# Three of eight groups weighed on GpSimd, and the high half of an operand sent earlier

## What was changed

Group 6 joins groups 0 and 3 in AWAY. The sums over nodes on VectorE are cut and ordered anew: groups 7, 3, 6 and 0 alone, 1 with 2 and 4 with 5. The first half's `yhi` rows are sent as soon as `yhi` exists, its `ylo` rows when `ylo` exists. Behind the last pass stand one more weighing on GpSimd and one more relu on ScalarE.

```diff
-AWAY = [0, 3]
+AWAY = [0, 3, 6]
 NEAR = [s for s in range(GROUPS) if s not in AWAY]
 
-SUMS = {1: [(-1, [6, 7])], 2: [(-1, [3])], 4: [(0, [1, 2])], 5: [(0, [0])], 7: [(0, [4, 5])]}
+SUMS = {1: [(-1, [7]), (-1, [3])], 3: [(-1, [6])], 4: [(0, [1, 2])], 5: [(0, [0])], 7: [(0, [4, 5])]}
...
-            def load_y(half):
+            def load_y(half, parts):
-                for k, part in enumerate((yhi, yhi, ylo, ylo)):
+                for k, part in parts:
                     sp.dma_start(yt[CIN * STACK * k:CIN * STACK * (k + 1), half * YPAD:half * YPAD + GROUP],
                                  part[half * CIN * HALF:(half + 1) * CIN * HALF, :]).then_inc(yt_in[half], 16)
+            high = ((0, yhi), (1, yhi))
+            low = ((2, ylo), (3, ylo))
...
             def iteration(i, more_x=True):
                 if more_x:
                     sp.wait_ge(y_mm, i + 2)
                     load_x(bass.ds(i * XCOLS + 2 * XCOLS, XCOLS))
+                sp.wait_ge(y_hi_done, i + 2)
+                sp.wait_ge(l0_done, i * GROUPS + GROUPS // 2)
+                load_y(0, high)
                 sp.wait_ge(y_split, i + 2)
-                sp.wait_ge(l0_done, i * GROUPS + GROUPS // 2)
-                load_y(0)
+                load_y(0, low)
                 sp.wait_ge(l0_done, i * GROUPS + GROUPS)
-                load_y(1)
+                load_y(1, high + low)
...
             body(ITERS - 1, last=True)
+            weigh_away(ITERS - 1, AWAY[-1])
...
             body(ITERS - 1, last=True)
+            h1_away(ITERS - 1, AWAY[-1])
```

More of the change, by code:

```diff
@@ L383, in _ @@
             load_x(slice(XCOLS, 2 * XCOLS))
+            sp.wait_ge(y_hi_done, 1)
+            load_y(0, high)
             sp.wait_ge(y_split, 1)
-            load_y(0)
-            load_y(1)
+            load_y(0, low)
+            load_y(1, high + low)
             def iteration(i, more_x=True):
```

## What the kernel has to compute

```python
def _layer(x, A, W, b, g, be, m, v, relu):
    x = jnp.einsum('btvc,co->btvo', x, W)
    x = jnp.einsum('uv,btvo->btuo', A, x)
    x = x + b
    x = (x - m) * (g * jax.lax.rsqrt(v + EPS)) + be
    if relu:
        x = jax.nn.relu(x)
    return x
x = _layer(x, A, W0, b0, g0, be0, m0, v0, relu=True)
x = _layer(x, A, W1, b1, g1, be1, m1, v1, relu=True)
x = _layer(x, A, W2, b2, g2, be2, m2, v2, relu=False)
return x.mean(axis=2)          # mean over the 75 nodes
```

## Where the time went without the edit

| | before |
|---|---|
| median of 3 runs | 3001.51 us (2999.19 to 3002.7) |
| the profiled execution: time, span | 3001.53 us, 2999.7 us |
| TensorE busy | 2768.9 us (92%) |
| VectorE busy | 2725.8 us (91%) |
| ScalarE busy | 2544.5 us (85%) |
| GpSimd busy | 1960.2 us (65%) |
| GpSimd, low part of the A product (L418) | 1640 times, mean 900 ns |
| one pass, from y product to y product in the chain of waits | 11.09 us (1007.39 to 1018.48) |
| TensorE in 100 to 1000 us: granted clock, busy | 1.00, 900.00 of 900.00 us |

### Its profile

How to read it: one execution, slowest core, us unless ns; L and a number is a source line. 1 busy time by engine, 2 the same in 40 slices (tenths; PEclk the granted TensorE clock), 3 DMA queues, 4 the chain that set the end, 5 groups by cost and what they waited for, 6 DMA issues and landing times.

```text
span 2999.7 us, 98993 instructions
## 1 busy us (share of the span) xinstructions
PE 2768.9 (92%) x29427; PEld 2230.8 (74%) x29427; DVE 2725.8 (91%) x5408; ACT 2544.5 (85%) x6077; POOL 1960.2 (65%) x2216
## 2 busy tenths in 40 slices
PE   0999999999999999999999999999999698777776
PEld 0888888888888888888888888888888577533333
DVE  6999999999999999999999999999999756478887
ACT  0999999999999999999999999999999321187886
POOL 0778887887888788878887888887888300023223
PEclk9999999999999999999999999999999655588888
DMA  6000000000000000000000000000000000000000
GB/s 136 11 10 10 10 10 10 10 10 10 10 10 10 10 10 10 10 10 10 10 10 10 10 10 10 10 10 10 10 10 10 2 0 0 0 4 6 6 5 7
DMA packets 149710, 34.61 MB, mean 12 GB/s; under 512 B 147982, under 2 KB 148494, under 8 KB 148814
## 3 DMA queue, kind: packets, MB, share of 16 engines
q1 hardware_dynamic: 149692, 34.40, 6.1%
HBM read 9.94 MB, written 2.10 MB: 4 GB/s over the span
## 4 chain that ended last, share of the span: by engine, by line
PE 81%; issue 10%; POOL 4%; DVE 3%; DMA 1%; SPq 1%; POOLq 0%; ACT 0%; DVEq 0%; ACTq 0%
PE bank L1059 38%; PE bank L1075 27%; PE bank L1047 10%; POOL xs L478 3%; PE bank L1041 1%; DMA xs<-in_x 1%; PE bank L1165 1%; PE bank L1153 1%; PE bank L1148 1%; PE bank L1158 1%; DVE xs L862 1%; PE bank L1204 1%; PE bank L1144 1%; SPq L365 0%; DVE xs L865 0%
## 5 line engine op out<-in xcount | busy, mean ns | idle before, releaser
L418 POOL TENSOR_TENSOR ptlo<-pt,pthi 128x375 f16<-128x375 f32 x1640 | 1458.7, 900 | 475.1 <-ACT pthi L504 475.0
L1059 PE MATMUL bank<-ablklo,h0hi 125*128 125x150 f16 (+1 forms) x4920 | 1168.9, 238 | 0.0
L1059 PE MATMUL bank<-ablkhi,h0hi 125*128 125x150 f16 (+1 forms) x4920 | 1132.3, 241 | 0.9 <-DVE h0lo L740 0.9
L1059 PE MATMUL bank<-ablkhi,h0lo 125*128 125x150 f16 (+1 forms) x4920 | 1128.5, 239 | 0.0
L740 DVE SCALAR_TENSOR_TENSOR h0lo<-bank,h0hi 125x384 f16<-125x384 f32 x1640 | 906.9, 553 | 68.0 <-ACT h0hi L499 13.5
L504 ACT ACTIVATE pt<-bank 128x375 f32<-128x375 f32 x1640 | 801.7, 489 | 75.7 <-PE bank L1059 3.5
L499 ACT ACTIVATE h0hi<-bank 125x384 f16<-125x384 f32 x1640 | 827.6, 505 | 7.3 <-PE bank L1047 7.3
L504 ACT ACTIVATE pthi<-bank 128x375 f16<-128x375 f32 x1640 | 798.9, 487 | 0.0
L753 DVE SCALAR_TENSOR_TENSOR q<-bank,col,abar 128x375 f32<-128x375 f32 x1230 | 739.4, 601 | 1.1 <-PE bank L1075 0.9
L1047 PEld LDWEIGHTS bank<-w0b,yt 72*128 72x128 f16 x4920 | 400.2, 100 | 230.1 <-DMA yt<-ylo 70.8
L764 DVE TENSOR_REDUCE hbar<-q 128x750 f32 (+1 forms) x615 | 568.4, 924 | 0.2
(11 more groups left out here) (198 smaller groups left out, 2672.1 us busy)
## 6 DMA issues: line engine op xcount, KB each, us to landing
yt<-yhi SPq DMA_DIRECT2D x820, 8.8 KB
yt<-ylo SPq DMA_DIRECT2D x820, 8.8 KB
xs<-in_x SPq DMA_DIRECT2D x10, 720.7 KB, 21.0
xcur<-xs SPq DMA_DIRECT2D x205, 35.2 KB, 2.2
out<-xs SPq DMA_DIRECT2D x32, 64.0 KB, 1.7
ew<-in_ew SPq DMA_DIRECT2D x3, 512.0 KB
bn1row<-in_bn1t SPq DMA_DIRECT2D x1, 320.0 KB, 3.5
bn2row<-in_bn2t SPq DMA_DIRECT2D x1, 160.0 KB, 4.8
```

The lines of the kernel that those rows point to most:

```text
L418: pool.tensor_tensor(ptlo[:, s % PBUF, :], pt[:, s % PBUF, :], pthi[:, s % PBUF, :], ALU.subtract)\
L1059: mm = pe.matmul(bank[2 + s % 2][:, c0:c0 + width], h[:, s % HBUF, b * C:(b + 1) * C], a[0:BLOCK, ABASE[b]:ABASE[b] + width], start=first, ...
```

## Expected

TensorE's chain was taken to bound the first stage. The h1away wait and what follows it make a pass 11.95 us instead of 11.09, times 205, +176 us: 3175 us, range 3085 to 3215.

## Measured

New time over old: 1.048, so slower.

| | before | after |
|---|---|---|
| median | 3001.18 us (2999.19 to 3002.7, 4 runs) | 3145.63 us (3143.68 to 3145.95, 4 runs) |
| the profiled execution's span | 2999.7 us | 3144.2 us |
| ratio, 95% interval | | 1.048 (1.0462 to 1.0499) |
| TensorE busy / VectorE busy | 2768.9 / 2725.8 us | 2822.3 / 2645.0 us |
| ScalarE busy / GpSimd busy | 2544.5 / 1960.2 us | 2596.1 / 2154.7 us |

The kernel became 144.5 us slower. Per pass that is 144.5 / 205 = 0.70 us, the difference of the two passes; the clock was full in both.

What follows compares the result with a forecast made beforehand.

Steps and rivals of the forecast that it cites:

- A forecast of 3175 us: Whole kernel: 3175 us, range 3085 to 3215; faster 0.06, within 0.2% 0.04, slower 0.90.
- A pass of 11.95 us: First stage: w1 of group 4 near T+7.75, then three clean groups and the y product (4.19 us); before, 11.09 us.
- the one from the freed buffer to the low part of group 3: ScalarE: relu of group 0, freed near T+3.4, holds the copies of group 3 behind it to T+4.9.
- the start of the relu: ScalarE: relu of group 0 must wait on h1away until the weighing of group 6 ends near T+3.4, instead of T+2.65.
- the time from that low part to w1 of group 4: GpSimd: low part 3, weighing and low part 4 follow T+4.9, so w1 of group 4 starts near T+7.75.
- The copy of group 1: ScalarE: a relu of about 0.45 us ahead moves its start from T+0.20 to near T+0.65; high part ends near T+1.5.
- Sending the first half's high rows early gains nothing: First l0: the 0.13 us loss goes (27 us), but 0.2 us would come back at GpSimd's low part, weighing, low part.
- VectorE is not what TensorE waits for: VectorE: it is relieved of one weighing, but TensorE does not wait for it; no size given.
- The smaller price: GpSimd: low part 1, weighing, low part 2 put w1 of group 2 near T+4.4 against T+4.0, a 0.4 us stall.
- The rival: GpSimd and ScalarE absorb the third group in their slack; only the DMA wait goes, ending at 2975 us; faster 0.06.

## Review

### Why the prediction was right about the size, and where a step of it failed

The main cause of the slowdown of 144.5 us is the single buffer between ScalarE's relu and GpSimd's weighing. Times in a pass are counted here from T, the start of TensorE's w1 product (the weights of layer 1) of group 7. The relus of group 6 and of group 0 of the next pass are only two steps apart. The relu of group 0 must wait for the weighing of group 6 and starts at T+3.37 instead of T+2.65, and behind that relu, in ScalarE's order, stand the copies of group 3 that GpSimd and then TensorE need. With a buffer for each of the three groups the changed kernel took 3032.5 us instead of 3145.6: 113 us of the 144.5. With the single buffer kept and the weighing of group 6 cut to a fifth of its columns, so that it ended early, the kernel took 3031.5 us. The remaining 31 us are ScalarE's third relu itself: with own buffers and that relu cut to a fifth of its columns, the kernel took 3000.5 us.

- *A forecast of 3175 us, range 3085 to 3215, slower with 0.90.* Measured 3145.6 us. The wait for the buffer, the stalls at w1 of groups 2, 3 and 4, and the next pass's start 4.2 us behind group 4 are all in the trace after.
- *A pass of 11.95 us, w1 of group 4 near T+7.75.* Measured 11.80 us and T+7.60. The sum was 0.15 us a pass too long, 0.15 x 205 = 31 us. The mis-sized term is the one from the freed buffer to the low part of group 3, put at 1.5 us (T+3.4 to T+4.9): from the start of the relu of group 0 to that low part it was 1.40 us after (1011.78 to 1013.18) and 1.41 us before. The other 0.05 us lie in the start of the relu, at T+3.37 instead of T+3.4, and in the time from that low part to w1 of group 4, 2.83 us instead of 2.85. The copy of group 1 came at T+0.55 instead of T+0.65, but low part 1 began at T+1.49 where T+1.5 was put, so that early copy did not shorten the sum. Behind T+4.9 the steps that the prediction names (low part, weighing, low part) come to T+7.6 only; the rest of T+7.75 stands for the time from the end of a low part to w1, which it does not name and which was 0.13 us at group 2.
- *Sending the first half's high rows early gains nothing, since the wait for them hides part of GpSimd's series.* That held: the kernel before with the early rows alone took 3001.6 us, although the wait for the rows had gone; w1 behind the weighing stalled 0.20 us instead of 0.08. In the changed kernel, undoing the early rows gave 3145.9 us.
- *VectorE is not what TensorE waits for.* Its busy time fell by 80.8 us (2725.8 to 2645.0) while the kernel grew by 144.5.
- *The smaller price is GpSimd's series of low part, weighing and low part on group 6, a stall of 0.4 us at w1 of group 2.* This step failed. The stall was there, 0.30 us, but it was not a price of its own: once the buffer was free, cutting GpSimd's weighing of group 6 to a fifth moved the time only from 3032.5 to 3029.9 us, because w1 of group 4 then starts at T+7.05 whether or not group 2 has stalled. That time is set by ScalarE, whose copies of group 3 come 0.16 us later than before (low part 3 at T+4.22 instead of T+4.06), as a third relu ahead of them uses up its gaps; with that relu cut to a fifth, low part 3 was back at T+4.07. The forecast of the time did not suffer, as its sum did not add this stall.

The rival, that ScalarE and GpSimd take the third group in their slack, looks good by busy shares (85% and 65%). These are means over the whole execution: from 100 to 1000 us, within the passes, before had ScalarE busy 97% and GpSimd 80% (871.28 and 722.98 of 900 us). GpSimd did take its part, as the kernel with own buffers and the short relu weighed the whole third group in 3000.5 us; ScalarE did not, as its slack lay in other steps than the work: with own buffers and the whole relu it ran without a gap from the relu of group 6 past the copies of group 3 (998.42 to 1004.19 in that trace), and its idle times came only later in the pass.

The Trainium skill (Perfetto Trace Analysis, section Optimization Strategy) says that one gap repeating over a stretch on the engine that should be busy can mean that buffers are too few. The trace agrees: TensorE stalled three times in each pass, by 0.90 us in all, and ScalarE once, for 0.44 us before the relu of group 0 (90.1 us over 204 passes). With a buffer for each group ScalarE's idle there was gone, and TensorE's stalls were down to 0.34 us a pass.

### What to carry to other kernels

Before moving work to an engine with idle time, write down when in the pass each operand must be ready, and what stands behind the new instruction in that engine's order; a third user of a one-place buffer changes the distance between two users, here from three steps to two. Two small stalls in a row on one engine may be one slack: removing the first can move its time into the second and give nothing. When a fix for the main cause leaves a rest, shorten one engine's part at a time: here the rest of 31 us stayed when GpSimd's weighing was cut short and went when ScalarE's relu was.

### What the runs showed of the hardware

- ScalarE's records grew when its instructions ran without a gap, while the distance of their starts stayed. In the kernel after, copies that started 0.36 to 0.38 us apart have records of 0.48 us where ScalarE had waited and up to 0.60 us at the end of an unbroken run (1016.36). Starts, not durations, tell what one more instruction costs: the third relu held ScalarE for 0.46 us (1008.30 to 1008.76), while the mean record of the relus is 0.602 us.
- GpSimd's multiplication of 128x375 took a median of 0.986 us in the kernel after, where all groups use one h1away. With own buffers the median was 0.851 us, with 0.85 us for groups 3 and 6 and 0.98 us for group 0, the first of the three buffers. Within that kernel the groups differ in the place of h1away and of the result; the place of the result differs in the kernel after as well, where all took about 0.99 us. Why the place of the input matters was not tried. It does not explain the 113 us: with the single buffer and a short weighing of group 6 the other weighings stayed at 0.98 to 1.00 us, and the time was the same as with own buffers.
